# A two-layer graph network: the radial MLP's first layer fed with stacked bf16 pieces through DRAM, its third layer issued inside the edge sums, one record per unit, bias on VectorE

## The chip, the cores and the metric

The kernel runs on one core of one Trainium2 chip. The metric is the device time of one execution in microseconds. The kernel before takes 4214.34 us (median of three runs, 4211.13 to 4217.43).

## What is computed

The network has 6250 nodes with 256 features, and 206,250 directed edges sorted by destination. It has two layers, each added to its input, each behind a layer norm and a ReLU (`h`). The first layer is `x + h @ W_self + segment_sum(h[src] * w) @ W_neighbor + bias`. The second layer weighs what it gathers with the result of a small MLP over 16 numbers per edge, the radial MLP:

```python
r = jax.nn.silu(edge_rbf @ M1)      # 16 -> 64
r = jax.nn.silu(r @ M2)             # 64 -> 64
r = jax.nn.silu(r @ M3)             # 64 -> 64
tpw = (r @ M4).reshape(-1, 4, C)    # 64 -> 4 x 64
x0 = up0[snd]; x1 = up1[snd]        # gathered rows of the source nodes
m0e = tpw[:, 0] * x0 * sh0[:, None] + tpw[:, 3] * jnp.einsum('ecx,ex->ec', x1, sh1) * inv3
msg0 = jax.ops.segment_sum(m0e, rcv, num_segments=n)   # and msg1, three components
```

The messages then go through products with node-wise weights, a polynomial and a batch norm over all nodes.

## The kernel before, in words

Edges are taken in 202 **units** of 1024 (`NU`), each two halves `j` of four groups of 128 edges. The program has five stages: a prologue (layer norm, table `h_tab` of the rows to gather, checks of the index lists), the edge stage of the first layer, a short dense stage between the layers, the edge stage of the second layer, and the final stage.

**The edge stage of the first layer** is where the change is. It sums 166 of the units by gathering: GpSimd issues, for each group of 128 edges, one indirect DMA that fetches 128 rows of 1 KB of `h_tab` (`gather`, L628), eight to a unit; VectorE builds a 128x128 matrix for each group with the edge weight at the edge's destination column (`hot`, L950); TensorE multiplies the two and adds up the unit in a PSUM bank (`sums`, L819), and VectorE adds that bank to the accumulator (`add`, L964). There are two buffers for gathered rows, so the gathers of unit i+2, half j, wait until `sums` has read unit i, half j (semaphore `summed1`). The edges of the other 36 units go another way, by groups of 32 **chunks**: a chunk needs three bf16 matmuls of 343 columns (`chunk`, L828) from matrices that VectorE (`chunk_one`, L971 and L972) and ScalarE (`pieces`, L660) make, VectorE adds the result (`chunk_add`, L983), and at the end of each group TensorE multiplies the matrix so collected with all of `h` (`dense`, L838). The stage has nine groups (loop `k` of `NPER`), each of 18 gathered units, 32 chunks and 22 steps of the radial MLP, and four units behind them (`LEFT`). The tuples `BUILDS`, `STEPS` and `HIS` say how many chunks, MLP steps and blocks of the dense product stand in each of the 18 units: chunks in the first 13 (2, 3, 2, 3, ...), steps in turn 2 and 1 in the first 12, the dense product in the last 5. `TILED` names five units that also carry a tile of 125 nodes of `x + h @ W_self + bias` (L849, L855, L857, L1041, L1048).

**The radial MLP** runs inside this stage, one unit of 1024 edges per step, and its third activation goes to a DRAM table `r_tab` for the second layer. A step `m` has, on TensorE: `first` (L778, four matmuls of 128 columns in fp32 from the transposed attributes `attr_t`, weights `m1_sb` with M1 placed eight times among zeros), `second` (L784, 512 columns, fp32), any chunks that stand there, `third` (L789, 512 columns), the `sums` of that half unit, and a transpose of the attributes for a later step (L771), whose result VectorE copies out of PSUM (`copy_attr`, L997). ScalarE applies Silu after each (L668, L675, L686). `third` writes the same PSUM bank `ZA` as `first`, so it waits until ScalarE has read the first result (`r1_ready`).

SyncE's queue loads, in program order and each behind its own wait: for each unit the source indices (L562, 16 bytes in a piece), the destinations (L568) and the weights (L569), then 64 KB of attributes for a step (L574), tiles of `x` and `h` (L579, L580). ScalarE's queue stores `r_tab` and `x1_tab`. On every engine the order of instructions is that in which the code is written; only semaphores tie the engines together.

## Time and profile before

| | |
|---|---|
| time, median of three runs | 4214.34 us (4211.13 to 4217.43) |
| profiled execution: time / span | 4215.61 us / 4213.8 us |
| prologue, to the first gather | 0 to 60.9 us |
| edge stage of the first layer, first to last gather | 60.9 to 1862.2 us |
| dense stage, to the first gather of the second layer | 1862.2 to 1978.7 us |
| edge stage of the second layer | 1978.7 to 4010.6 us |
| final stage | 4010.6 to 4213.8 us |
| gathers in the two edge stages | 1328 and 1616 |

In the rows below, PE is TensorE, PEld its weight loads, DVE VectorE, ACT ScalarE, POOL GpSimd, and SPq, ACTq the queues from which SyncE and ScalarE issue DMAs. A row of the order of time has the start in us, the length in us, engine and line, operation, output and input, how many instructions it merges, and in brackets the engine's idle time before them with what ended it. An fp32 matmul stands as two records. Merged matmuls overlap with the next row at their end, so the distance from one row's start to the next row's start is what they take of the engine.

### The profile page before, as it was taken

Reading aid. Unit: us, or ns where it says so; the run is one execution under the profiler, and the core shown is the slowest. Engines: PE = TensorE matmul, PEld = TensorE weight load, DVE = VectorE, ACT = ScalarE, POOL = GpSimd, SP = SyncE. Lnnn points to the kernel's source line nnn. Section 1 sums busy time; section 2 is a strip of 40 time slices with the busy share of each in tenths; the row PEclk is TensorE's granted clock in tenths of the full one; section 3 lists DMA queues with packets and bytes.
Section 4 is the critical chain, followed back from the end, with each engine's and each line's share of the span. In section 5 each row is a group of like instructions: output and inputs, shape, how many; then the busy total and the mean of one; then the engine's idle time right before and its main releaser. Section 6 shows DMA issues by size and latency. Waiting matters only on the chain. (4 is left out here: it accounts for less than half of the span.)

```text
span 4213.8 us, 88515 instructions
## 1 busy us (share of the span) xinstructions
PE 3736.1 (89%) x23398; PEld 2830.1 (67%) x23398; DVE 2881.2 (68%) x7520; ACT 2030.8 (48%) x6662; POOL 2868.4 (68%) x3000
## 2 busy tenths in 40 slices
PE   3999998989999999987999999999999999999974
PEld 2676777767676767676666666666666666666654
DVE  6646555554646464645888888888888888888866
ACT  4434333343434343426555555555555555555532
POOL 5676776767676666652777777777777777777712
PEclk9999999999999999999999999999999999999987
DMA  6555555555555454556444445454544454444423
GB/s 206 158 139 155 142 149 145 145 151 140 159 135 160 130 157 135 154 151 233 132 134 132 134 132 134 131 134 132 134 132 134 131 134 132 133 132 132 134 79 116
DMA packets 633403, 596.45 MB, mean 142 GB/s; under 512 B 414102, under 2 KB 485927, under 8 KB 632376
## 3 DMA queue, kind: packets, MB, share of 16 engines
q0 software_dynamic: 142384, 386.86, 32.9%
q1 hardware_dynamic: 453156, 146.30, 14.2%
q10 hardware_dynamic: 37576, 59.98, 4.1%
q8 instruction: 117, 1.92, 0.2%
q14 instruction: 170, 1.39, 0.1%
HBM read 500.61 MB, written 92.25 MB: 141 GB/s over the span
## 5 line engine op out<-in xcount | busy, mean ns | idle before, releaser
L1188 POOL DMA_INDIRECT work<-up_tab,work x1616 | 1539.8, 953 | 497.1 <-issue 450.0
L628 POOL DMA_INDIRECT acc<-h_tab,edge_sb x1328 | 1255.4, 945 | 575.0 <-issue 480.4
L1471 ACT ACTIVATE work<-work 128x64 f32<-128x64 f32 x4848 | 1201.3, 334 | 835.9 <-DMA work<-up_tab,work 835.9
L1499 PE MATMUL ps<-mlp,work 128*128 128x128 f32 x3232 | 763.7, 318 | 151.1 <-DVE work L1544 139.7
L1499 PEld LDWEIGHTS ps<-mlp,work 128*128 128x128 f32 x3232 | 492.4, 192 | 479.7 <-issue 292.5
L1486 PE MATMUL ps<-m_diag,work 128*128 128x512 f32 x1616 | 803.1, 620 | 10.3 <-DMA work<-r_tab 10.3
L819 PEld LDWEIGHTS ps<-work,acc 128*128 128x128 f32 x5312 | 640.4, 193 | 113.3 <-issue 98.0
L819 PE MATMUL ps<-work,acc 128*128 128x128 f32 x5312 | 649.8, 276 | 10.4 <-DVE work L950 10.4
L1502 PE MATMUL ps<-mlp,work 128*128 128x32 f32 x3232 | 628.6, 277 | 0.0
L660 ACT ACTIVATE edge_sb<-edge_sb 128x128 bf16<-128x128 bf16 x867 | 284.6, 391 | 513.4 <-DVE edge_sb L972 491.6
L1501 PE MATMUL ps<-mlp,work 128*128 128x32 f32 x3232 | 497.4, 236 | 0.0
L1502 PEld LDWEIGHTS ps<-mlp,work 128*128 128x128 f32 x3232 | 493.0, 193 | 0.0
L1501 PEld LDWEIGHTS ps<-mlp,work 128*128 128x128 f32 x3232 | 492.9, 193 | 0.0
L950 DVE TENSOR_SCALAR work<-ps,edge_sb 128x128 f32<-128x128 f32 x1328 | 450.8, 403 | 7.8 <-DVE work L1013 1.4
L1486 PEld LDWEIGHTS ps<-m_diag,work 128*128 128x128 f32 x1616 | 279.4, 193 | 208.0 <-issue 197.5
L1542 DVE TENSOR_TENSOR work<-ps,work 128x768 f32<-128x768 f32 x404 | 384.6, 952 | 0.0
L1535 DVE TENSOR_TENSOR work<-work 128x256 f32<-128x256 f32 x404 | 171.9, 426 | 300.4 <-ACT work L1471 295.7
L997 DVE COPY acc<-ps 128x128 f32<-128x128 f32 x202 | 58.9, 292 | 445.5 <-PE ps L771 443.1
L789 PE MATMUL ps<-mlp,m_sb 128*128 128x512 f32 x404 | 229.5, 650 | 128.5 <-ACT mlp L668 128.5
L1539 DVE TENSOR_TENSOR work<-ps,work 128x512 f32<-128x512 f32 x404 | 276.4, 684 | 1.4 <-PE ps L1486 1.3
L1221 DVE TENSOR_TENSOR mlp<-mlp,work 128x512 f32<-128x512 f32 x404 | 260.2, 687 | 0.0
L778 PE MATMUL ps<-acc,m_sb 128*128 128x128 f32 x1616 | 227.0, 284 | 22.9 <-issue 14.8
(241 smaller groups left out, 4055.9 us busy)
## 6 DMA issues: line engine op xcount, KB each, us to landing
r_tab<-acc ACTq DMA_DIRECT2D x202, 256.0 KB
work<-r_tab SPq DMA_DIRECT2D x202, 256.0 KB
work<-up_tab,work POOLq DMA_INDIRECT x1616
acc<-h_tab,edge_sb POOLq DMA_INDIRECT x1328
mlp<-in_edge_attr SPq DMA_DIRECT2D x198, 64.0 KB
h_tab<-work SPq DMA_DIRECT2D x10, 640.0 KB, 6.7
work<-x_tab SPq DMA_DIRECT2D x1, 6400.0 KB, 21.4
x_tab<-mlp ACTq DMA_DIRECT2D x50, 125.0 KB
```

The source lines that it names most:

```text
L628: pool.indirect_dma_start(out=rows_1[:, s, q, :], out_offset=None, in_=h_tab, in_offset=bass.IndirectOffsetOnAxis(ap=idx_1[:, i % 3, q:q + ...
L660: last = nc.scalar.activation(hot_lo[:, c % 2, w, :], hot_lo[:, c % 2, 3, :], ACT.Copy, scale=cols[:, 2 + w, c % GC:c % GC + 1])
L819: mm = nc.tensor.matmul(sums_ps[s][:, half * WU:(half + 1) * WU], rows_1[:, s, q, half * P:(half + 1) * P], hot_u[:, s, q, :], start=(q == ...
L950: last = nc.vector.tensor_scalar(hot_u[:, s, q, :], ps[:, IOTA, 0:WU], rel_1[:, q:q + 1], wgt[:, s, q:q + 1], ALU.is_equal, ALU.mult)
L1188: pool.indirect_dma_start(out=rows_g[:, s, q, :], out_offset=None, in_=table, in_offset=bass.IndirectOffsetOnAxis(ap=idx[:, s, q:q + 1], a ...
L1471: last = nc.scalar.activation(x1s[:, j, v, g, :], rows_g[:, s, q, (v + 1) * C:(v + 2) * C], ACT.Copy, scale=sh[:, s, a:a + 1])
L1486: mm = nc.tensor.matmul(ps[:, 2 * j + two, :], r3[:, s, (2 * j + two) * P:(2 * j + two + 1) * P], m4_diag[:, :, :].rearrange("p h d -> p ( ...
L1499: nc.tensor.matmul(bank[:, 0:4 * W], pair[:, 2, :], hot[:, 1:5, :].rearrange("p a w -> p (a w)"), start=(g == 0), stop=False)
L1501: nc.tensor.matmul(bank[:, 4 * W:5 * W], pair[:, 0, :], hot[:, 0, :], start=False, stop=False)
L1502: mm = nc.tensor.matmul(bank[:, 5 * W:6 * W], pair[:, 1, :], hot[:, 0, :], start=False, stop=(g == G - 1))
L1539: nc.vector.tensor_tensor(to[:, :, 0:6:5, :], t[:, :, 0:2, :], bc(up[:, :, 0, :], 2, 2), ALU.mult)
L1542: nc.vector.tensor_tensor(to[:, :, 1:4, :], bc(t[:, :, 3, :], 2, 3), up[:, :, 1:4, :], ALU.mult)
```

## The change

It has five parts, all in or for the edge stage of the first layer.

1. The attributes come from the host already laid out by feature (128 rows of 512 bytes to a unit). VectorE splits each fp32 number in three bf16 pieces (`split`); SyncE stores them to a new DRAM table `pc_tab`, the first piece three times, the second three times, the last twice, 256 KB to a unit in rows of 256 bytes (`store_cut`), and loads them back as `stack`, 128 partitions of 2 KB, in which a partition holds one feature of one copy (`load_stack`). M1 is split in the same way once, in the prologue. `first` is then two bf16 matmuls of 512 columns that add in PSUM. The transpose and `copy_attr` go away.
2. `third` moves from ahead of the `sums` of its half unit to their middle.
3. Indices, destinations and weights of a unit are one record of 96 bytes a partition, one DMA where there were three (`load_rec`), loaded three units ahead.
4. The tile's bias is added on VectorE to the loaded `x`; its matmul (L855) goes away.
5. The prologue loses the copies of the padded tails of the inputs (the host pads them) and eight loads of M1; it gains 16 small DMAs that place the pieces of M1.

```diff
+NUA = NU + 3
+COPIES = (0, 3, 6, 8)
...
+    pc_tab = nc.dram_tensor("pc_tab", [NUA, COPIES[-1], P, P], BF16).ap()
...
+        stack = [mlp[:, 2048:2560].bitcast(BF16), edge_sb[:, 1120:1632].bitcast(BF16)]
+        pieces_1 = rbf_sb[:, 0:3 * P].bitcast(BF16).rearrange("p (b w n) -> p b w n", b=2, w=3)
+        left_1 = rbf_sb[:, 3 * P:4 * P]
...
-        dsti_1 = edge_sb[:, 896:912].bitcast(I32).rearrange("p (s k) -> p s k", s=2)
-        wgt = edge_sb[:, 912:928].rearrange("p (s k) -> p s k", s=2)
+        rec_1 = flat23[:, 12552:12624].rearrange("p (s k) -> p s k", s=3)
+        rec_i = rec_1.bitcast(I32)
...
-                def load_idx(u, k9, i):
-                    for j in range(2):
-                        sp.wait_ge(got1[(i + 1) % 2][j], k9 * (16 * G))
-                    sp.dma_start(idx_1[:, i % 3, :].rearrange("p (j g) -> p j g", g=G), unit_of(src_u, u)).then_inc(idx_in[i % 3], 16)
-                def load(u, use, i):
-                    s = i % 2
-                    sp.wait_ge(hot1[s], use)
-                    sp.dma_start(dsti_1[:, s, :].rearrange("p (j g) -> p j g", g=G), unit_of(dst_u, u)).then_inc(dst_in[s], 16)
-                    sp.dma_start(wgt[:, s, :].rearrange("p (j g) -> p j g", g=G), unit_of(w_u, u)).then_inc(dst_in[s], 16)
-                def load_attr(w, b, turn):
-                    sp.wait_ge(attr_tp, turn - 1)
-                    sp.dma_start(attr[:, b, :].rearrange("p (j n) -> p j n", j=2), unit_of(a16_u, w)).then_inc(attr_in[b], 16)
+                def load_rec(u, k9, use, i):
+                    if i >= 3:
+                        sp.wait_ge(hot1[(i + 1) % 2], use)
+                        sp.sem_inc(s_turn, 1)
+                        for j in range(2):
+                            sp.wait_ge(got1[(i + 1) % 2][j], k9 * (16 * G))
+                    sp.dma_start(rec_i[:, i % 3, :], row_of(rec, u)).then_inc(rec_in[i % 3], 16)
+                def load_attr(v, c):
+                    if not isinstance(v, int) or v >= 2:
+                        sp.wait_ge(split_done, pz * SPLITS + v - 1)
+                    sp.dma_start(attr[:, c % 2, :], row_of(attr16, v)).then_inc(attr_in[c % 2], 16)
+                def store_cut(v, c):
+                    sp.wait_ge(split_done, pz * SPLITS + v + 1)
+                    for w in range(3):
+                        a, b = COPIES[w:w + 2]
+                        sp.dma_start(pc_tab[ds(v, 1), a:b].rearrange("o c p e -> (o p) c e"),
+                                     bc(pieces_1[:, c % 2, w, :], 1, b - a)).then_inc(cut_out[c % 2], 16)
+                def load_stack(v, k11, c):
+                    sp.wait_ge(cut_out[c % 2], (pz * ((STORES + 1 - c % 2) // 2) + k11 + (c // 2 + 1)) * 48)
+                    sp.sem_inc(s_turn, 1)
+                    if not isinstance(v, int) or v >= 2:
+                        sp.wait_ge(z1_ready, pz * NU + v - 1)
+                    sp.dma_start(stack[c % 2], pc_tab[ds(v, 1)].rearrange("o c (f g) e -> (o c f) (g e)", g=8)).then_inc(stack_in[c % 2], 16)
...
-                            load_idx(start + (k * U + (i + 1)), k * UP + i // 2, i + 1)
-                            load(start + (k * U + i), pz * R1 + k * UP + i // 2, i)
+                            done = k * UP + i // 2 + 1
+                            load_rec(start + (k * U + (i + 3)), done, pz * R1 + done, i + 3)
                             for m in range(V_SUM[i], V_SUM[i + 1]):
-                                load_attr(k * VU + (m + 3), (m + 3) % 2, pz * NU + k * VU + (m + 3))
+                                load_stack(k * VU + (m + 3), k * (VU // 2), m + 3)
+                                store_cut(k * VU + (m + 5), m + 5)
...
-                def turn_attr(b, turn, half):
-                    pe.wait_ge(attr_in[b], half * 16 + 16)
-                    nc.tensor.transpose(ps[:, ZB, 0:P], attr[:, b, :], ident[:, :]).then_inc(attr_tp, 1)
-                def first(turn, r3_before):
-                    pe.wait_ge(attr_copied, turn + 1)
+                def first(b, half, r3_before):
+                    pe.wait_ge(stack_in[b], half * 16 + 16)
                     pe.wait_ge(r3_ready, r3_before)
-                    for q in range(4):
-                        mm = nc.tensor.matmul(ps[:, ZA, q * P:(q + 1) * P], m1_sb[:, q, :], attr_t, start=True, stop=True)
+                    for h in range(2):
+                        mm = nc.tensor.matmul(ps[:, ZA, :], m1_w[:, h, :], stack[b][:, h * 512:(h + 1) * 512], start=(h == 0), stop=(h == 1))
                     mm.then_inc(z1_ready, 1)
 
                 def second(turn):
 
                     pe.wait_ge(r1_ready, turn + 1)
+                    pe.wait_ge(r2_ready, turn)
                     nc.tensor.matmul(ps[:, ZB, :], m2_sb[:, :], r1, start=True, stop=True).then_inc(z2_ready, 1)
...
-                    nc.tensor.matmul(tile_ps[0:TR, :], ones[:, 0:TR], bias_sb[:, :], start=True, stop=False)
                     for b in range(2):
-                        mm = nc.tensor.matmul(tile_ps[0:TR, :], hT[:, b * P:b * P + TR], ws_sb[:, b, :], start=False, stop=(b == 1))
+                        mm = nc.tensor.matmul(tile_ps[0:TR, :], hT[:, b * P:b * P + TR], ws_sb[:, b, :], start=(b == 0), stop=(b == 1))
...
+                                sums(use, k9, i, j, (0, G // 2))
                                 if j < STEPS[i]:
                                     step_b(k, m)
-                                sums(use, k9, i, j)
-                                if j < STEPS[i]:
-                                    step_c(k, m)
+                                sums(use, k9, i, j, (G // 2, G))
                                 if j == 0 and i in TILED:
...
-                def copy_attr(turn, z1):
-                    dve.wait_ge(attr_tp, turn + 1)
-                    dve.wait_ge(z1_ready, z1)
-                    nc.vector.tensor_copy(attr_t, ps[:, ZB, 0:P]).then_inc(attr_copied, 1)
+                def split(v, k11, c):
+                    b = c % 2
+                    n = pz * SPLITS + v
+                    dve.wait_ge(attr_in[b], (pz * ((LOADS + 1 - b) // 2) + k11 + (c // 2 + 1)) * 16)
+                    dve.wait_ge(cut_out[b], (pz * ((STORES + 1 - b) // 2) + k11 + c // 2) * 48)
+                    nc.vector.tensor_copy(pieces_1[:, b, 0, :], attr[:, b, :]).then_inc(split_step, 1)
+                    dve.wait_ge(split_done, n)
+                    dve.wait_ge(split_step, n * 3 + 1)
+                    nc.vector.tensor_tensor(left_1, attr[:, b, :], pieces_1[:, b, 0, :], ALU.subtract).then_inc(split_step, 1)
+                    dve.wait_ge(split_step, n * 3 + 2)
+                    nc.vector.tensor_copy(pieces_1[:, b, 1, :], left_1).then_inc(split_step, 1)
+                    dve.wait_ge(split_step, n * 3 + 3)
+                    nc.vector.tensor_tensor(pieces_1[:, b, 2, :], left_1, pieces_1[:, b, 1, :], ALU.subtract).then_inc(split_done, 1)
...
+                    nc.vector.tensor_tensor(xt_in[0:TR, :], xt_in[0:TR, :], bias_sb[0:TR, :], ALU.add).then_inc(tile_xb, 1)
...
-                                        turn = pz * NU + k * VU + (V_SUM[i] + j + 2)
-                                        copy_attr(turn + 1, turn + 1)
+                                        m = V_SUM[i] + j + 6
+                                        split(k * VU + m, k * (VU // 2), m)
...
+    three = np.stack([src.astype(np.int32), dst.astype(np.int32), weight.astype(np.float32).view(np.int32)])
+    laid["edge_records"] = three.reshape(3, NU, 2, P, G).transpose(1, 3, 0, 2, 4).reshape(NU, P, 24)
+    rbf = padded("edge_attr_16", 0.0).reshape(NU, 2, P, 2, 2, R).transpose(0, 5, 4, 1, 3, 2).reshape(NU, P, P)
+    laid["edge_attr_16"] = np.concatenate([rbf, np.zeros((NUA - NU, P, P), rbf.dtype)])
```

TensorE, the first step of the first unit of a group, before (L778 is `first`, L784 `second`, L789 `third`, L819 the sums of the half unit, L771 the transpose):

```order
L778 MATMUL ps<-acc,m_sb 128x128 [waits r3_ready,attr_copied]
L778 MATMUL ps<-acc,m_sb 128x128 x3
L784 MATMUL ps<-mlp,m_sb 128x512 [waits r1_ready]
L789 MATMUL ps<-mlp,m_sb 128x512 [waits r2_ready]
L819 MATMUL ps<-work,acc 128x128 [waits added1_0,hot1_0]
L819 MATMUL ps<-work,acc 128x128 x7
L771 MATMUL ps<-ident,mlp 128x128 [waits attr_in1]
```

The same place now (L791 is `first`, L798 `second`, L803 `third`, L828 the sums):

```order
L791 MATMUL ps<-mlp,m_w 128x512 [waits r3_ready]
L791 MATMUL ps<-mlp,m_w 128x512
L798 MATMUL ps<-mlp,m_sb 128x512 [waits r2_ready]
L828 MATMUL ps<-work,acc 128x128 [waits added1_0,hot1_0]
L828 MATMUL ps<-work,acc 128x128 x3
L803 MATMUL ps<-mlp,m_sb 128x512 [waits r2_ready,r1_ready]
L828 MATMUL ps<-work,acc 128x128 x4
```

Five fp32 matmuls of 128 columns have become two bf16 ones of 512, and four matmuls of the sums now stand between `second` and `third`.

SyncE's queue, the second unit of a group, which has one step and a tile, before:

```order
L562 ISA [waits got1_11,got1_10]
L562 DMA edge_sb<-in_src 128x2x4
L568 DMA edge_sb<-in_dst 128x2x4 [waits hot1_1]
L569 DMA edge_sb<-in_edge_weight 128x2x4
L573 REGISTER_ALU
L574 ISA [waits attr_tp]
L574 DMA mlp<-in_edge_attr 128x2x64
```

and now (L555 is the record, L577 the stack, L568 the three stores, L561 the attributes):

```order
L555 ISA [waits hot1_1,got1_11,got1_10]
L555 DMA acc<-in_edge_records 128x24
L573 ISA
L576 ISA [waits cut_out1]
L577 DMA edge_sb<-pc_tab 128x1024 [waits z1_ready]
L565 REGISTER_ALU
L568 ISA [waits split_done]
...
L561 ISA [waits split_done]
L561 DMA mlp<-in_edge_attr 128x128
```

A step's DMAs have become five for one, and the load of the stack stands behind the record's wait for both halves of the unit's gathers.

VectorE, between the matrices for the next unit's first half and the first chunk, before (L950 the matrices, L997 `copy_attr`, L971 and L972 the chunk):

```order
L950 TENSOR_SCALAR work<-ps,edge_sb 128x128 x3
L995 ISA
L996 REGISTER_ALU [waits attr_tp]
L997 COPY acc<-ps 128x128 [waits z1_ready]
L969 ISA
L971 TENSOR_SCALAR edge_sb<-ps,edge_sb 128x128 [waits chunk_ps]
```

and now (L953, L1002 to L1009 `split`, L974):

```order
L953 TENSOR_SCALAR work<-ps,edge_sb,acc 128x128 x3
L1000 ISA
L1001 ISA [waits attr_in0]
L1002 CAST rbf_sb<-mlp 128x128 [waits cut_out0]
...
L1005 TENSOR_TENSOR rbf_sb<-mlp,rbf_sb 128x128 [waits split_step]
...
L1007 CAST rbf_sb<-rbf_sb 128x128 [waits split_step]
...
L1009 TENSOR_TENSOR rbf_sb<-rbf_sb 128x128 [waits split_step]
...
L974 TENSOR_SCALAR edge_sb<-ps,edge_sb 128x128 [waits chunk_ps]
```

One copy has become four dependent operations, behind waits for a load and for a store.

## Rows read from the trace of the kernel before

**Rows 1.** Busy time by stretch: start:end, length, engines, clock, DMA share, GB/s

```profile
60.90:1862.20 1801.30, 1636.74 (x10924) 1290.93 (x10925) 1000.16 (x2966) 675.43 (x1519) 1255.44 (x1328) 1.00 0.53 147
484.90:595.30 110.40, 101.10 (x632) 74.99 (x632) 69.86 (x201) 49.03 (x120) 75.61 (x80) 1.00 0.58 159
```

**Rows 2.** The gathers of the first layer: durations, idle time before them

```profile
L628 POOL DMA_INDIRECT acc<-h_tab,edge_sb x1328: 940/946/1030, 60.9 to 1861.2; - x190
  issue: 480.4, 1241
  PE ps L819: 92.4, 80
```

**Rows 3.** GpSimd in order of time, two gathers in sequence and one behind a stop

```profile
887.49 0.95 POOL L628 DMA_INDIRECT acc<-h_tab,edge_sb  x1 [0.30 <-issue]
888.75 0.94 POOL L628 DMA_INDIRECT acc<-h_tab,edge_sb  x1 [0.30 <-issue]
890.87 0.94 POOL L628 DMA_INDIRECT acc<-h_tab,edge_sb  x1 [1.18 <-PE ps L819]
```

**Rows 4.** The gathers of the second layer

```profile
L1188 POOL DMA_INDIRECT work<-up_tab,work x1616: 942/946/1166, 1978.7 to 4009.6; - x180
```

**Rows 5.** TensorE in order of time, two steps of one unit

```profile
884.38 1.16 PE L778 MATMUL ps<-acc,m_sb 128*128 128x128 f32 x8
885.38 1.02 PE L784 MATMUL ps<-mlp,m_sb 128*128 128x512 f32 x2
887.15 1.12 PE L789 MATMUL ps<-mlp,m_sb 128*128 128x512 f32 x2 [0.75 <-ACT mlp L668]
888.11 1.95 PE L819 MATMUL ps<-work,acc 128*128 128x128 f32 x16
889.89 0.27 PE L771 MATMUL ps<-ident,mlp 128*128 128x128 f32 x1
890.00 0.60 PE L828 MATMUL ps<-edge_sb 128*128 128x343 bf16 x3
890.55 1.16 PE L778 MATMUL ps<-acc,m_sb 128*128 128x128 f32 x8
...
893.32 1.13 PE L789 MATMUL ps<-mlp,m_sb 128*128 128x512 f32 x2 [0.31 <-ACT mlp L668]
```

**Rows 6.** Waits of TensorE, whole stage

```profile
PE ps L789 <- ACT mlp L668: 128.5, 200, 0.8
```

**Rows 7.** VectorE by line: count, busy us, mean ns

```profile
L997 DVE COPY acc<-ps 128x128 f32<-128x128 f32 x202 | 58.9, 292 | 445.5 <-PE ps L771 443.1 <-issue 2.4
L1005 DVE TENSOR_SCALAR work<-work 32x128 int32<-32x128 int32 x10 | 2.2, 217 | 0.3
L1034 DVE TENSOR_TENSOR edge_sb<-edge_sb 128x32 f32<-128x32 f32 x10 | 1.9, 192 | 0.3
```

**Rows 8.** DMA queues, 400 to 1600 us: packets, MB, share of 16 engines' time

```profile
q1 hardware_dynamic: 136168, 18.32, 9.7%
q10 hardware_dynamic: 23340, 39.24, 9.3%
```

**Rows 9.** Loads of 256 KB by SyncE: KB, median us from issue to landing

```profile
mlp<-h2t_tab SPq DMA_DIRECT2D x13, 256.0 KB, 3.1
```

**Rows 10.** The last tiles of the stage, in order of time

```profile
1853.53 0.70 PE L855 MATMUL ps<-bias_sb,ones 128*125 128x256 f32 x2 [1.96 <-DVE acc L1041]
1855.24 1.91 PE L784 MATMUL ps<-mlp,m_sb 128*128 128x512 f32 x2
...
1856.36 0.34 SPq L580 DMA_DIRECT2D acc<-h_tab  x1
...
1860.57 0.43 PE L849 MATMUL ps<-ident,acc 125*128 125x125 f32 x2 [0.28 <-DMA acc<-h_tab]
...
1876.31 0.42 DVE L1048 TENSOR_TENSOR mlp<-acc,ps 125x256 f32<-125x256 f32 x1 [4.40 <-PE ps L857]
```

**Rows 11.** The start of the stage: the first gather that stopped

```profile
82.58 0.94 POOL L628 DMA_INDIRECT acc<-h_tab,edge_sb  x1 [1.87 <-PE ps L819]
```

209 lines of the change are left out of this document (108 added, 101 removed).

## The prediction

> **What bounds the kernel now.** I read the page's stretches first. The edge stage of the first layer is 1801.3 us, and in it TensorE is busy for 1636.7 us, 91% [rows 1]. That looks like a stage bound by TensorE alone. The next view is GpSimd's gathers: 1328 of them start between 60.9 and 1861.2 us [rows 2]. In order of time they follow each other at 1.25 us (0.95 us of work and 0.30 us between two) unless something stops them [rows 3]. 1327 such distances are 1658.8 us, the whole is 1800.3 us, so the gathers stood still for 141.6 us, and where the profile names a cause it is `sums` on TensorE, which still had to read the buffer [rows 2, 3]. So two engines are close: TensorE sets the pace now, and GpSimd would need 1659 us for the stage if nothing stopped it. The gathers of the second layer show that GpSimd really can be the bound: 1616 of them in 2030.9 us, 1.2575 us each, stops included [rows 4].
>
> The stops come in the units with chunks. From 484.9 to 595.3 us there are 80 gathers, ten units, so a pair of units (one with two MLP steps, one with one step and three chunks) takes 22.08 us [rows 1], where GpSimd needs 20.0. There are about six such pairs in each of nine groups.
>
> **TensorE after the change.** Prices are distances between starts [rows 5]. `first` takes 1.00 us (884.38 to 885.38). Three bf16 matmuls of 343 columns take 0.55 us, 0.53 ns a column, so two of 512 take 0.55 us: 0.45 us saved. The transpose takes 0.11 us, saved. TensorE waits 0.75 us before `third`, or 0.31 us where a chunk stands between, for ScalarE's Silu [rows 5]; in all 128.5 us over 200 steps [rows 6]. Half of the sums (0.89 us) now stands there, so I take the wait as gone; if it is not covered, this part comes back. The bias matmul (256 fp32 columns, half of `third`'s 0.96 us) is 0.48 us, 50 times. A pair saves 3 x 0.56 + (0.75 + 0.75 + 0.31) + 0.48 = 4.0 us and needs 18.1 us. A group saves 22 x 0.56 + 128.5 / 9 + 5 x 0.48 = 29 us of about 196, and GpSimd needs 18 x 10 = 180. All of TensorE's saving together is about 260 us; only the first 16 us a group can be cashed, for then GpSimd is the bound.
>
> **VectorE.** `copy_attr` goes (0.29 us [rows 7]). The four operations of `split` are not in the trace. The nearest: a subtraction of 32 columns takes 0.19 us [rows 7] and one of 256 columns 0.42 us [rows 10], so 0.29 us for 128; a copy is between 0.22 us (128 integers, SBUF to SBUF) and 0.29 us (from PSUM) [rows 7]. Sum 1.02 to 1.16 us; I take 1.1. VectorE is busy 69.9 us in five pairs [rows 1], 14.0 a pair; after, 14.0 + 3 x (1.1 - 0.29) + 0.42 for the bias = 16.8 us of 20. It fits, but it is the next engine behind. The waits in `split` (for attributes and for the store two steps earlier) have about a step of lead, some 6 us, and behind them are only work for the next unit and the next chunk, each made one ahead.
>
> **The DMA engines.** A pair uses 0.58 x 110.4 x 16 / 5 = 205 us of engine time out of 320 at the new pace [rows 1]. SyncE's packets (queue q1) cost 0.097 x 19200 / 136168 = 13.7 ns each at 135 bytes, ScalarE's stores (q10) run at 39.24 MB in 1786 us, 22 GB/s for one engine [rows 8]. A step adds a store of 1024 packets of 256 bytes, 14.0 us by the first price, and a load of 256 KB in 2 KB rows, 11.9 us by the second. A pair adds 3 x 25.9 = 78 us and loses 1664 small packets, 23 us: 260 of 320, 81%. So it is not the bound by these prices. The price of a 256-byte packet written to DRAM is not in the trace: its lower bound is 13.7 ns, its upper 76 ns (ScalarE's packets of 1.7 KB [rows 8]). I take 14 to 20, since it is far nearer in size to the first. The engines are full at 33 ns (217.7 + 3072 packets = 320).
>
> The Trainium skill (DMA: Bandwidth & Descriptors, Specifications) says that transfers below 512 bytes are read, modified and written back; it speaks against the 256-byte rows of `pc_tab`. If that doubles a packet's time, the pair would need 303 of 320 us, nearly full, and the time would move towards the first rival below. No row here shows a store of such rows.
>
> **The new round trip.** In SyncE's order the load of the stack for step m+3 stands behind the record's wait for both halves of unit i, and step m+1, in the second half of the same unit, needs it. So there is a loop over two units: four gathers 5.0, landing, issue of record and stack 0.8, landing of the stack, then `first`, `second`, `third` and the sums 0.55 + 1.0 + 0.96 + 1.78 = 4.3, which release the gathers of unit i+2. Without landings that is 10.1 us of 20; the landings may take 9.9 us together. A load of 256 KB lands in 3.1 us [rows 9]; late in this stage a 125 KB load issued by 1856.70 is there at 1860.57, 3.9 us [rows 10]. Twice 3.9 is 7.8: it fits with 2 us to spare.
>
> **The sum**, against the profiled execution of 4215.6 us:
> - The gathers. At 1.25 us throughout they give back 141.6 us; at the second layer's 1.2575 us, 1327 take 1668.7 and give back 131.7. I take the latter, since that stage has the small hiccups of a stage that GpSimd bounds: -131.7.
> - The start of the stage. Now the first stop, 1.57 us, is at 82.58 us [rows 11]. After, attributes must be loaded, split, stored (3 us) and loaded again (3.1 us) before the first `first`, some 6 us later, of which TensorE's shorter steps regain a part: +5 (0 to +8).
> - The prologue: four small operations on VectorE's chain, 0.2 us each, +0.8. The 16 DMAs on ScalarE's queue fit under VectorE's checks, and the removed tail copies were under them too: 0.
> - The end of the stage: its last tiles form a chain of loads [rows 10], and TensorE will be less far behind the last gathers: -3 (0 to -8).
>
> -131.7 + 5 + 0.8 - 3 = -129 us. On the median of 4214.3 us, 1.3 us below the profiled execution, that is **4085 us**. The likeliest case's own range is 4066 (no hiccup, no start cost, the whole end) to 4112 (TensorE or VectorE late in a part of the pairs).
>
> **The rivals.**
> - *The round trip or VectorE binds in the chunk pairs.* The DMA engines go from 58% to over 80% busy, and landings of 3.1 to 3.9 us were seen at the lower load. With 10.9 us for both landings, or VectorE at 21 us a pair by its waits, a pair takes 21 us: 54 us over 54 pairs, 4140 us. For it: three engines would be over 80% and tied in order. Against it: every buffer has a step of lead. Chance 0.22.
> - *VectorE's copies stop GpSimd.* If each of 404 copies from SBUF to SBUF held GpSimd up for its 0.2 us, the gathers would take 81 us longer: 4166 us. Against it: no gather of this stage is longer than 1.03 us although such copies exist (the integer operations of 0.22 us) [rows 2, 7], though they are only a few dozen. Chance 0.08. The Trainium skill (SBUF — State Buffer, Who interferes with whom) states this rule, that a VectorE copy in its two-port mode locks GpSimd out of the port it needs to write descriptors; by it the time would be this rival's.
> - *Slower: the 256-byte stores fill the DMA engines.* At 50 ns a packet a pair needs 217.7 + 153.6 = 371 us of engine time, 23.2 us; six pairs and 60 us are 199 us a group against 196 now, and as a whole about +40 us: 4255 us. It decides from 44 ns, where a pair takes its present 22.08 us. Against it: 13.7 ns in the only rows of small packets. Chance 0.09, with all else that would lose time, such as TensorE's clock: behind a wait of 1.96 us two matmuls took 1.91 us instead of 1.02 [rows 5, 10], and TensorE will now wait for gathers; at 18 of 20 us it can lose 2 us a pair for nothing.
> - *No change*: the stops were not TensorE's doing. Against it stands the named releaser [rows 2, 3]. Chance 0.03.
> - My forecast: 0.58.
>
> **How the numbers follow.** The range of 8 in 10 takes the likeliest case and most of the first rival: 4064 to 4160 us. A measurement of this kernel tells 0.2% (8 us) from no change. The first two rivals and the forecast are all faster, 0.88; same 0.03; slower 0.09.
>
> **What would show it.** Right: distances of 1.25 to 1.26 us between nearly all gathers of the first layer, with stops only at the start; TensorE waiting for gathers or the stack, no longer for L668; the stage 1660 to 1680 us long; the second layer as before. Wrong: gathers stopped behind `sums` in each chunk pair, with TensorE waiting for the stack (round trip) or for VectorE (its in-order waits); gathers longer than 0.95 us (the copies); DMA share near 1.0 in the chunk units (the stores).

## The result, and the profile after

| | before | after | ratio (95%) |
|---|---|---|---|
| time, median | 4212.74 us (4 runs) | 4285.88 us (4 runs, 4268.85 to 4299.13) | 1.0171 [1.0145, 1.0198] |
| profiled execution | 4215.6 us | 4294.4 us | |
| its span | 4213.8 us | 4292.3 us | |

The change makes the kernel 1.7% slower. The forecast was 4085 us, and slower had a chance of 0.09. The whole loss lies in the edge stage of the first layer, as the lengths below show. The first view is busy time by stretch, columns as in [rows 1]: the stage up to 1900 us (its last gather starts at 1943.8), 110 us in its middle, and the second layer's edge stage.

```profile
62.00:1900.00 1838.00, 1524.59 (x9169) 1202.11 (x9170) 1150.53 (x3576) 661.30 (x1503) 1223.29 (x1292) 0.92 0.69 197
490.00:600.00 110.00, 88.14 (x465) 65.03 (x464) 73.40 (x223) 44.15 (x108) 70.67 (x75) 0.90 0.75 210
2060.00:4100.00 2040.00, 1893.35 (x11295) 1368.15 (x11296) 1651.09 (x4037) 1203.74 (x4849) 1536.32 (x1616) 0.99 0.49 132
```

TensorE is now busy for 83% of the stretch instead of 91%, at a granted clock of 0.92 instead of 1.00. GpSimd starts 75 gathers in 110 us where 80 took 110.4 [rows 1]. The gathers themselves answer to [rows 2]:

```profile
L651 POOL DMA_INDIRECT acc<-h_tab,acc x1328: 940/946/1066, 61.4 to 1943.8; - x190
  issue: 426.4, 1226
  PE ps L828: 228.6, 102
```

One gather lasts as long as before. What grew is GpSimd's standstill behind `sums` (L828), from 92.4 to 228.6 us; its other idle time ("issue") fell from 480.4 to 426.4. The distance from the first gather to the last grew from 1800.3 to 1882.4 us: 82 us, against 78.5 us more span. The second layer's gathers take 2027.3 us from first to last, 3.6 less than before. So the question is what made `sums` late. TensorE's waits in the stage up to 1900 us (who waits, for whom, us in total, times, longest), to be read against [rows 6]:

```profile
PE ps L859 <- DMA acc<-h_tab: 227.0, 44, 7.5
PE ps L791 <- DMA mlp<-pc_tab: 21.9, 2, 21.0
PE ps L791 <- issue: 18.7, 8, 2.8
PE ps L803 <- ACT mlp L691: 17.5, 31, 3.6
PE ps L838 <- ACT edge_sb L683: 16.6, 15, 1.9
PE ps L828 <- DVE work L953: 8.3, 7, 1.3
PE ps L791 <- DMA edge_sb<-pc_tab: 5.2, 4, 1.8
```

The wait for the Silu ahead of `third` fell from 128.5 to 17.5 us, as forecast. The stack is nearly always there: 21.0 of its 27 us are one wait at the start. Instead TensorE waits at L859, which is `tile_a`, the transposes of a 125-row tile of `h_tab` that `load_tile` brings. Before, that wait was worth 3 us:

```profile
PE ps L849 <- DMA acc<-h_tab: 3.3, 3, 2.4
```

SyncE's own waits in the stage:

```profile
SPq L552 <- DVE work L953: 592.9, 96, 12.6
SPq L554 <- DMA acc<-h_tab,acc: 233.4, 76, 10.1
SPq L568 <- DVE rbf_sb L1009: 78.7, 57, 3.6
```

SyncE has time left, but spends it at the head of each unit: L552 and L554 are `load_rec`, which in unit i waits until VectorE has made the indicator (`hot`, the matrices with the edge weights) of unit i and until the gathers of unit i have landed. L568 is `store_cut`, which waits for `split`. One tile in order of time (start, duration):

```profile
802.15 0.37 SPq L555 DMA_DIRECT2D acc<-in_edge_records  x1
...
802.86 0.33 SPq L577 DMA_DIRECT2D edge_sb<-pc_tab  x1
...
803.48 1.87 SPq L568 DMA_DIRECT2D pc_tab<-rbf_sb  x3
...
805.69 0.37 SPq L561 DMA_DIRECT2D mlp<-in_edge_attr  x1
...
806.33 0.32 SPq L582 DMA_DIRECT2D acc<-in_x  x1
...
806.75 0.44 SPq L583 DMA_DIRECT2D acc<-h_tab  x1
...
813.09 0.44 PE L859 MATMUL ps<-ident,acc 125*128 125x125 f32 x2 [4.86 <-DMA acc<-h_tab]
...
814.14 3.24 PE L828 MATMUL ps<-work,acc 128*128 128x128 f32 x16
```

The record goes out when its wait ends, at 802.15. The step's five transfers follow, and the tile's second load is issued 4.6 us later and lands 6.3 us after its issue. TensorE has stood for 4.9 us, and its next 16 matmuls of `sums` take 3.24 us instead of the 1.95 us of [rows 5]. Two stretches, while the train is issued and behind the wait, show the granted clock and the DMA share (the third and the second column from the end):

```profile
802.00:808.00 6.00, 6.00 (x38) 4.22 (x36) 4.51 (x14) 3.96 (x10) 4.59 (x5) 1.00 1.02 278
813.00:818.00 5.00, 4.91 (x26) 4.52 (x27) 3.22 (x10) 0.28 (x1) 1.08 (x2) 0.66 0.24 76
```

While the tile's load is issued the 16 DMA engines are full (1.02), though over the whole stage their share is 0.69. Behind the wait the granted clock is 0.66: for part of these 5 us it stood at the lower of its two levels (1.2 GHz). GpSimd then stops, where [rows 3] had 1.18 us:

```profile
818.20 0.94 POOL L651 DMA_INDIRECT acc<-h_tab,acc  x1 [3.82 <-PE ps L828]
```

### The profile page after: what moved, and what is told of

Its sections match the earlier page's. It is cut to its first block and busy times, and to the rows that moved or that the text cites. A ratio compares the mean times of both kernels' runs of the same rounds, so it can differ in the third digit from the quotient of the medians.

```text
span 4292.3 us, 89678 instructions
## 1 busy us (share of the span) xinstructions
PE 3663.9 (85%) x21884; PEld 2776.5 (65%) x21884; DVE 3047.8 (71%) x8185; ACT 2026.8 (47%) x6662; POOL 2867.4 (67%) x3000
## 5 line engine op out<-in xcount | busy, mean ns | idle before, releaser
L651 POOL DMA_INDIRECT acc<-h_tab,acc x1328 | 1257.9, 947 | 655.0 <-issue 426.4
L828 PEld LDWEIGHTS ps<-work,acc 128*128 128x128 f32 x5312 | 744.5, 211 | 194.0 <-issue 173.7
L828 PE MATMUL ps<-work,acc 128*128 128x128 f32 x5312 | 752.1, 294 | 12.7 <-DVE work L953 8.3
L953 DVE TENSOR_SCALAR work<-ps,edge_sb,acc 128x128 f32<-128x128 f32 x1328 | 450.5, 402 | 9.7 <-DVE edge_sb L948 2.2
L986 DVE TENSOR_TENSOR acc<-acc,ps 128x343 f32 x288 | 148.8, 517 | 259.4 <-PE ps L838 238.4
L967 DVE TENSOR_TENSOR acc<-acc,ps 128x256 f32 x166 | 69.8, 421 | 267.3 <-PE ps L828 171.4
L803 PE MATMUL ps<-mlp,m_sb 128*128 128x512 f32 x404 | 223.2, 634 | 19.3 <-ACT mlp L691 19.0
```

Source lines behind the costliest of these rows:

```text
L651: pool.indirect_dma_start(out=rows_1[:, s, q, :], out_offset=None, in_=h_tab, in_offset=bass.IndirectOffsetOnAxis(ap=rec_i[:, i % 3, q:q + ...
L828: mm = nc.tensor.matmul(sums_ps[s][:, half * WU:(half + 1) * WU], rows_1[:, s, q, half * P:(half + 1) * P], hot_u[:, s, q, :], start=(q == ...
L953: last = nc.vector.tensor_scalar(hot_u[:, s, q, :], ps[:, IOTA, 0:WU], rel_1[:, q:q + 1], rec_1[:, r, 16 + q:17 + q], ALU.is_equal, ALU.mult)
```

## The experiments

Theory Q, the queue: SyncE issues in order, so a load that stands behind the record's wait and behind a train of four or five issues comes late for the step or tile of its own unit; a late load stops TensorE, late sums stop GpSimd. Rivals: T, the traffic of 1024 packets of 256 bytes a step makes the landings late, in whatever order they are issued; R, the record's wait alone is at fault; D, the new chain of split, store, load and `first` is too long.

"Length" is first to last gather; "stops" is GpSimd's time behind `sums`; "loads" is TensorE's time behind the tile, stack and attributes up to 20 us behind the last gather, rounded (in the kernels with the stack 20 to 23 us of it are one wait at the start); clock and DMA share are of 62 to 1700 us. Each ratio is to runs of the kernel before on the same chip, where it took 4219 to 4232 us; between chips the ratios are the safer comparison.

| kernel | us | ratio to before | length | stops | loads | clock | DMA |
|---|---|---|---|---|---|---|---|
| before | 4213 | 1 | 1800.3 | 92.4 | 3 | 1.00 | .54 |
| after | 4285.9 | 1.0171 [1.0145, 1.0198] | 1882.4 | 228.6 | 264 | .92 | .69 |
| tile first | 4132.5 | 0.9789 [0.9773, 0.9806] | 1720.4 | 69.5 | 149 | .97 | .77 |
| record last | 4278.6 | 1.0128 [1.0107, 1.0148] | 1864.6 | 213.6 | 252 | .92 | .71 |
| tile a unit ahead | 4235.7 | 1.0016 [1.0002, 1.0031] | 1803.3 | 156.0 | 187 | .96 | .73 |
| store once | 4400.6 | 1.0399 [1.0375, 1.0422] | 1985.9 | 335.9 | 344 | .92 | .61 |
| double store | 4288.7 | 1.0129 [1.0106, 1.0153] | 1865.3 | 171.3 | 212 | .95 | .83 |
| tile from ScalarE | 4153.4 | 0.9832 [0.9815, 0.9848] | 1724.1 | 53.6 | 108 | .98 | .77 |
| tile first, record last | 4102.2 | 0.9714 [0.9697, 0.9730] | 1686.9 | 32.2 | 100 | .97 | .78 |
| steps, tile, record | 4104.9 | 0.9717 [0.9690, 0.9744] | 1687.4 | 25.7 | 91 | .98 | .78 |
| tile first, third ahead | 4172.8 | 0.9888 [0.9861, 0.9914] | 1756.4 | 71.8 | 76 | .98 | .76 |
| before, third inside | 4112.5 | 0.9738 [0.9722, 0.9754] | 1684.1 | 19.2 | 13 | .99 | .58 |
| all but the stack | 4110.8 | 0.9716 [0.9691, 0.9742] | 1693.1 | 30.7 | 64 | .99 | .54 |
| + transfers alone | 4397.1 | 1.0420 [1.0396, 1.0445] | 1986.4 | 320.6 | 263 | .94 | .68 |
| + same, tile first | 4356.5 | 1.0328 [1.0310, 1.0346] | 1946.4 | 276.9 | 233 | .94 | .69 |
| + same, tile first, record last | 4079.5 | 0.9655 [0.9639, 0.9671] | 1661.5 | 22.5 | 34 | 1.00 | .79 |
| + same, behind the tile | 4165.4 | 0.9866 [0.9844, 0.9887] | 1752.8 | 75.6 | 104 | .98 | .76 |
| no stack, tile first, record last | 4081.0 | 0.9649 [0.9630, 0.9667] | 1660.1 | 24.1 | 22 | 1.00 | .55 |

**Where the tile and the record stand.** In SyncE's unit the order is record, steps, tile. The first two kernels change one place each: tile, record, steps; and steps, tile, record.

```diff
+                            if i in TILED: load_tile(...)
                             load_rec(start + (k * U + (i + 3)), done, pz * R1 + done, i + 3)
                             for m in ...: load_stack; store_cut; load_attr
-                            if i in TILED: load_tile(...)
```

> The changed kernel with one edit: in a unit that carries a tile, SyncE issues the tile's two loads ahead of the record, the stack, the stores and the attributes, not behind them. Theory Q (the tile loads are late because of their place in SyncE's queue): TensorE's waits for the tile (227 us in 44 waits in the changed kernel's edge stage) vanish, its clock recovers from 0.92 to near 1.0, the gathers run at 1.25 to 1.26 us but for the start, and the whole takes 4080 to 4120 us. Rival T (the new traffic of 512 KB a step makes every landing late, and with it the stage): the waits move to the stack, the records or the sums, and the time stays over 4200 us. Rival C (TensorE's clock falls because the engine now has any gaps at all): the clock stays at 0.92 to 0.95 and the time at 4180 us or more.

> The changed kernel with one edit: the record's load, which waits for the gathers and for the edge matrices, goes to the end of the unit's DMAs, behind the stack, the stores, the attributes and the tile. Theory Q1 (within the queue it is the record's wait that makes the tile late): the waits for the tile fall to a small part of 227 us, and the time is 4080 to 4150 us. Theory Q2 (it is the train of five DMAs of the step ahead of the tile, some 4 us to issue, and their 256 KB of small packets): most of the waits stay, and the time is over 4200 us.

Moving one function ahead turns 1.7% lost into 2.1% won, but the forecast was 4080 to 4120 us with the wait gone and the clock near 1.0: 4132.5 us and 0.97 came, and TensorE's wait for the tile is only halved. Moving the record alone behind gives next to nothing, since the tile still stands behind the train: R falls as the only cause. The tile's wait with the tile first:

```profile
PE ps L859 <- DMA acc<-h_tab: 106.4, 40, 4.7
```

How long a late tile takes can be read from SyncE's and TensorE's rows: from the start of its second issue to the matmul that waited for it, between 100 and 1700 us. The median is 6.3 us in the changed kernel (38 tiles) and 8.3 us with the tile first (37 tiles). So the tile's load starts earlier but takes longer. With the tile first it goes out right behind the two trains of the unit before (issued from 659.57 to 666.45 us in one place, the tile's loads at 666.72 and 667.13), in the changed kernel behind one. To this extent T may be right; what else lengthens it is not shown.

**A unit earlier still.** The tile is loaded in the unit before its own, behind that unit's record and ahead of its steps.

> The changed kernel with the tile's two loads issued a whole unit earlier, right behind the record's load of the unit ahead of the one that carries the tile. With the loads only first in their own unit, 99 us of waits for the tile were left (38 waits of 2.6 us) and the gathers took 1720 us where 1659 is the floor. Theory Q (the loss is the tile's place in SyncE's queue, which itself runs with the unit): the waits for the tile go under 10 us, gathers within 1660 to 1690 us, 4080 to 4115 us. Rival T (traffic): no faster than 4125 us, with waits moved to the stack, the records or chunks. Rival C (the clock falls on any gap): TensorE's granted clock in the stage stays at 0.96 or less.

It missed. The time, the waits that moved to the stack and the clock of 0.96 are what rivals T and C had said; that order matters in spite of them is shown only by the last runs below. The tile's wait all but went, but the stack became late instead, although no more is issued:

```profile
PE ps L791 <- DMA edge_sb<-pc_tab: 89.5, 34, 3.8
PE ps L791 <- DMA mlp<-pc_tab: 84.4, 20, 20.8
PE ps L859 <- DMA acc<-h_tab: 13.3, 4, 6.8
```

So it isn't the tile as such. SyncE now also waits for the end of the tile before it (52.9 us in 40 waits), and the stack of a unit with two steps stands behind that wait and the tile's two loads. Which of these makes the stack late was not separated.

**Fewer bytes or more of them, on that kernel.** Once the three pieces are stored by one transfer (384 packets instead of 1024) and the stack is put together by eight loads; once the third piece is stored ten times instead of twice (2048 packets), with as many issues.

```diff
-                    for w in range(3): ... sp.dma_start(pc_tab[v, a:b], bc(pieces_1[:, c % 2, w, :]))
+                    sp.dma_start(pc_tab[v] ..., pieces_1[:, c % 2, :, :])
...
+                        for q in range(COPIES[w], COPIES[w + 1]): sp.dma_start(stack[c % 2][q * R:(q + 1) * R, :], one)
```

> The kernel with the tile's loads a unit ahead, and each bf16 piece stored once, in one DMA of 384 packets of 256 bytes in place of three DMAs with 1024; the stack is filled by eight loads of 16 partitions each. A step so writes 160 KB less but issues nine DMAs in place of five. Theory Q: within 10 us of the kernel with three stores, because GpSimd bounds the stage; somewhat slower if SyncE's nine issues of 0.35 us a step make the queue late again. Rival T (the stores' packets cost time): at least 20 us faster.

> The kernel with the tile's loads a unit ahead, and the third piece stored ten times in place of two: 2048 packets of 256 bytes a step in place of 1024, in the same three DMAs; the stack reads what it read. It prices the store's packets. By 13.7 ns a packet the DMA engines go from some 0.8 to 0.95 busy in the chunk units, and the time rises by 0 to 40 us (theory Q). If a packet costs 30 ns or more, the engines are more than full there and the time rises by 100 us or more (rival T).

Fewer bytes but ten issues a step instead of five: 165 us slower, at the lowest DMA share of the kernels with the stack. Both theories missed it. The step's eight loads now take SyncE 4 us, and TensorE waits for the last of them:

```profile
809.85 3.96 SPq L577 DMA_DIRECT2D mlp<-pc_tab  x8
818.41 1.04 PE L791 MATMUL ps<-mlp,m_w 128*128 128x512 bf16 x2 [6.51 <-DMA mlp<-pc_tab]
```

That is in line with the queue, but all eight loads also have to land, and no run separates that. The plain test of the packets, the same five transfers with 384 of them, has no result: five of the eight copies would never be written. Twice the packets and no more issues: 53 us slower, between the 0 to 40 of Q and the 100 of T. There the traffic does cost something, at a share of .83: TensorE waits 199 us for the stack instead of 174, and GpSimd's time between gathers grows from 419 to 462 us.

**Late tile in the kernel before.** 

> The kernel before with one edit: SyncE issues a tile's loads one place later, behind the index load of the next unit, which waits for all gathers of the tile's own unit. Nothing of the change is in it. Theory Q (a late tile by itself stops TensorE and lets its clock fall): TensorE waits for the tile in most of 45 places, the clock in the stage falls below 0.97, and the time rises by 40 to 200 us over the kernel before. Rival T: a late tile costs little by itself, under 15 us.

4229.58 us, ratio 0.9993 [0.9983, 1.0002]; TensorE waited 5 us for the tile. The expectation missed, because the edit makes nothing late: between 100 and 1700 us the tile is issued a median of 10.2 us ahead of its matmul instead of 11.0. It tells only how much slack was there, and what a late tile costs in the kernel before stays untested.

**The tile from another queue.** ScalarE loads the next tile behind its store of the last.

> The tile's two loads are issued by ScalarE, right behind its store of the tile before, and SyncE's queue keeps only the record and the five transfers of a step. Queue theory (whatever stands last in SyncE's queue comes late, the rest is as in the changed kernel): TensorE's 227 us of waiting for the tile (44 long waits) falls under 20, and with two issues fewer in the queue the time is at or a little below that of the kernel with the tile first: 4100 to 4135. Rival ScalarE: its two more issues a tile delay the Silus; TensorE's wait for them grows from 17.5 to over 60 us and the time is 4150 to 4190. Rival traffic (DMA share, not order, makes landings late): tile wait stays above 150 us, time 4250 or more.

4153.4 us, in the range of the rival: SyncE is relieved, but the waits for ScalarE's products (L801, L836) are 62 and 47 us, and the tile's is still 69 us, where under 20 was forecast. It is no better than the tile first.

**Both places.**

> In SyncE's unit: tile, then the steps, then the record, so that the wait on the gathers and the indicator no longer stands ahead of the stack. Queue theory: the stack comes sooner than with tile, record, steps (4133 us), TensorE's waits for it (43 us) halve, and the time is 4100 to 4130. Rival record: the record, now behind the steps' waits on the split and on z1, comes late, VectorE's indicator and the gathers wait for it: 4150 to 4200.

> In SyncE's unit: the steps, then the tile for the next unit, then the record, so that the tile stands behind no wait for gathers, and the stack neither. Queue theory: TensorE's 77.8 us (40 waits) for the tile falls under 30 and the stage, where GpSimd waits for the sums only 32 us as it is, shortens by 15 to 40: 4065 to 4095. Rival floor: GpSimd's issue already paces the stage (its 32 us is all that is left to give), the freed time turns up elsewhere: 4095 to 4105.

4102 and 4105 us: no difference. The second missed its range and met that of its rival. Its stage is still 27 us longer than the shortest in the table: 13 us of that are GpSimd's waits for the record, 2 us its stops behind `sums`, and 12 us the gathers' own time and the idle time between them that has no named cause.

**Parts of the change.** The third layer inside the sums alone; the same undone in the kernel with the tile first; and all of the change but the stack (and but the fifth part, the prologue).

```diff
+                                sums(use, k9, i, j, (0, G // 2))
                                 if j < STEPS[i]: step_b(k, m)
-                                sums(use, k9, i, j)
+                                sums(use, k9, i, j, (G // 2, G))
```

> The kernel before with one part of the change alone: the third layer between the two halves of the sums. Prediction's own step: the 128.5 us (200 waits) that TensorE stood before third for the Silu go, up to 50 of them come back as waits of turn_attr or of the sums for GpSimd; ratio 0.970 to 0.985, 4085 to 4150. If the round trip or GpSimd holds the stage anyway, 0.99 to 1.00, and the part was worth nothing.

> The changed kernel with the tile first, with the third layer put back ahead of the sums. If in that kernel TensorE's chain sets the pace, its wait for the Silu comes back (200 waits of some 0.5 us) and the time is 4200 to 4240. If SyncE's queue (landings) sets the pace, TensorE has slack where it waits for the stack and the tile, and the time is 4133 to 4160.

> The changed kernel without its first-layer part: third inside the sums, one record a unit and the bias on VectorE, but the attributes turned by TensorE and the first layer in float32 as before; SyncE issues one transfer a step instead of five. Queue theory: the loss of the change lies wholly in the first-layer part, so this is near the kernel with the third layer alone inside the sums (4112 us), a little below for the bias product that TensorE no longer makes (some 0.4 us for 49 tiles): 4085 to 4115. Rival record: the record's wait on the indicator and the gathers ahead of attributes and tile is itself a part of the loss: 4150 to 4250.

Moving the third layer is worth 2.6% by itself: 1800.3 to 1684.1 us between first and last gather. The record and the bias add nothing measurable. Everything that was lost, a ratio of 1.0171 against 0.9716, came with the part on the stack. But even without it the tile waits 47 us, since the record's wait stands ahead of it: it is issued a median of 5.2 us ahead of its matmul (32 late tiles). Put back ahead in the kernel with the tile first, the third layer costs 1%, and the wait for the Silu is there again (150.3 us); 4172.8 us lies between the two forecast ranges, and neither forecast holds.

**The transfers alone.** Into the kernel without the stack come the stack's transfers: in each step three stores of a constant (1024 packets of 256 bytes) and one load of 256 KB, ahead of the attributes and the tile. Nothing is computed from them, and no engine but SyncE is touched.

```diff
                             for m in range(V_SUM[i], V_SUM[i + 1]):
+                                extra_load(k * VU + (m + 1), k * (VU // 2), m + 1)
+                                extra_stores(k * VU + (m + 3), m + 3)
                                 load_attr(...)
```

> The kernel without the stack (4111 us), with the stack's transfers alone put back ahead of the attributes and the tile: in each step three stores of constants of the same packets and one load of 256 KB of them, which nothing uses. What the engines compute is as without the stack. Queue theory: four issues and a wait for the store's landing stand ahead of the tile in each of three steps of a tiled unit, TensorE's wait for the tile (some 5 us in all) grows to 60 to 220 us and the time is 4150 to 4290. Rival data path (the loss comes from the chain split, store, load, first, not from the queue): the tile wait stays below 20 us, 4105 to 4130. Rival landings (traffic slows the gathers): time above 4150 with GpSimd's issue time, not its wait for sums, grown.

> The same transfers, with the tile's loads ahead of the record and of them. Queue theory: the tile's wait falls to below half of that of the run with the tile behind, and the time to 4110 to 4140. Rival landings: same time as with the tile behind.

286 us lost with no work added to any computing engine: D is not needed for a loss of this size. The size and the victim were missed. Now it is the attributes that stand last in a step (up to 1980 us):

```profile
PE ps L797 <- DMA mlp<-in_edge_attr: 187.6, 82, 7.9
PE ps L877 <- DMA acc<-h_tab: 66.7, 37, 3.6
```

These kernels therefore show what transfers ahead of a wanted load can do, not the changed kernel's loss over again: there the attributes were loaded further ahead. With the tile first, the tile's wait all but went, the attributes' grew to 226 us, and 41 us came back, not the 260 or so of the forecast. Up to here T could still be true. The next two keep the traffic and change the places: the record last (tile, steps, record), and the extra transfers last (record, attributes, tile, extra).

> The extra transfers alone, with the order tile, steps, record, so that SyncE's 950 us of waiting for the indicator (a record for a later unit) stand ahead of neither attributes nor tile. Queue theory (a wait at the head of the unit and then the train behind it make the last load late): TensorE's 226 us for the attributes and 67 us for the tile fall below 60 together, GpSimd's wait for sums from 316 to below 60, time 4110 to 4150. Rival traffic (the landings themselves are slow behind 1024 small packets a step, whatever the order): above 4280.

> The extra transfers alone, issued last in the unit (record, attributes, tile, then the extra ones). Queue theory: nothing that TensorE waits for stands behind them but the next unit's record, for which nobody waits long; 4110 to 4150. Rival traffic: the same traffic in the same unit, above 4280.

The first is 318 us faster than the same transfers with the record first (better than its forecast), and the fastest kernel but for a tie. As the cause of the loss T falls. TensorE's waits in that kernel:

```profile
PE ps L797 <- DMA mlp<-in_edge_attr: 20.8, 17, 7.9
PE ps L877 <- DMA acc<-h_tab: 11.6, 4, 5.8
```

The view of GpSimd in order of time:

```profile
885.59 0.95 POOL L654 DMA_INDIRECT acc<-h_tab,edge_sb  x1 [0.30 <-issue]
886.84 0.95 POOL L654 DMA_INDIRECT acc<-h_tab,edge_sb  x1 [0.30 <-issue]
888.09 0.94 POOL L654 DMA_INDIRECT acc<-h_tab,edge_sb  x1 [0.30 <-issue]
```

and its stretch from 400 to 1600 us:

```profile
400.00:1600.00 1200.00, 1157.85 (x7876) 941.70 (x7875) 731.69 (x2181) 493.73 (x1113) 907.47 (x960) 1.00 0.80 223
```

960 gathers in 1200 us are 1.25 us each: next to nothing stops GpSimd, at a DMA share of 0.80 and a full clock. What the record's place does is one unit of lead. `load_rec` in unit i waits for the indicator and the gathers of unit i. Ahead of the steps, it holds back transfers that TensorE needs in this unit; behind them, they follow the wait of unit i-1, which was met a unit earlier. The rows show it: between 100 and 1700 us the tile is issued a median of 11.5 us ahead of its matmul and never late, where it was 5.5 us with the transfers ahead of it (32 late tiles); for the attributes the medians are 7.5 and 4.6 us. With the extra transfers last instead, the wait for the tile (80 us) and for the attributes (24 us) stays, and the kernel is 1.3% faster than the one before but 1.5% slower than without the transfers: the expectation of 4110 to 4150 missed by 15.

The chain D costs little: with the same transfers and the same order, the kernel with the stack has a ratio of 0.9714 and this one 0.9655. These 0.6% are all that the split, the data's way through DRAM and `first` from the stack cost together.

> No stack and no extra transfers, order tile, attributes, record in SyncE's unit. Queue theory: as with the extra transfers in this order (4079) or a little below, since traffic was free there: 4065 to 4080. Rival order: with the attributes turned by TensorE the wait of their loads for the turn before now stands ahead of the record, which comes late without a train to fill the time: 4085 to 4115.

4081.0 us, a microsecond outside the forecast and the same as 4079.5 within the runs: with loads in an order that gives them lead, 1024 small packets and 256 KB a step are free. This is also the version to keep: it beats the kernel before by 3.5%, and the best with the stack (4102 us, 2.9%) by some 0.6%, with the first layer in float32 and no table of pieces.

## Why the prediction was wrong, by its own steps

- **What bounds the kernel** was right. GpSimd's floor was put at 1668.7 us for the 1327 distances; 1661.5 and 1660.1 us were measured where `sums` stopped it for 22.5 and 24.1 us only. The gain of 131.7 us is there to be had: the stage became 140 us shorter, and 4081 us is 146 us under the kernel before on its chip. But it took another order of SyncE's queue, and the stack had no part in it. That 4081 lies so near the forecast of 4085 says nothing for the changed kernel, whose stage grew by 82 us.
- **The step that failed** is "The new round trip". It followed SyncE's order from the record's wait to the stack, and stopped there. `load_tile` stands behind both in the same unit, and TensorE wants the tile in the middle of that unit: wait, 4.6 us of train, 6.3 us of landing. The sum has no term for it; what stood there was a wait of 237 us over the stage. Its price is the run with the tile first: 1.0171 against 0.9789, 161 us of 4213. The record's wait ahead of everything is another 0.75% (0.9789 against 0.9714 with the record behind). The same section gave two landings 3.1 to 3.9 us each; the late tiles' median was 6.3 us. The rows of a wait that was nearly nothing (L849, 3 us) had been passed over because it cost nothing.
- **`third` inside the sums** was right. The wait went (128.5 to 17.5 us), and alone the part gives 2.6%, 112 us.
- **The stack's first layer** does what was said on TensorE: `first` takes 0.43 us between starts (818.53 to 818.96) where 0.55 was taken. It is worth nothing, since a kernel without it reaches GpSimd's floor too.
- **VectorE** was right in size. The four operations of `split` take 0.22, 0.29, 0.23 and 0.29 us (medians), 1.03 together; 1.1 was taken.

```profile
L1002 DVE CAST rbf_sb<-mlp x203: 210/216/469, 63.4 to 1883.7; 128x128 bf16<-128x128 f32 x102
L1005 DVE TENSOR_TENSOR rbf_sb<-mlp,rbf_sb x203: 291/292/358, 63.8 to 1884.0; 128x128 f32<-128x128 f32 x102
L1007 DVE CAST rbf_sb<-rbf_sb x203: 226/226/378, 64.1 to 1884.3; 128x128 bf16<-128x128 f32 x102
L1009 DVE TENSOR_TENSOR rbf_sb<-rbf_sb x203: 291/293/349, 64.4 to 1884.6; 128x128 bf16<-128x128 f32 x102
```

- **The DMA engines** were right as a verdict, low in price. Forecast was a share of 0.81 in the pairs with chunks; in the fast kernel with the same transfers it was 0.87 over five such pairs (640 to 740 us) and 0.80 over the stage, and the engines were no bound.

```profile
640.00:740.00 100.00, 97.70 (x626) 75.14 (x625) 70.96 (x206) 49.68 (x122) 75.62 (x81) 1.00 0.87 248
```

  A step's added transfers cost more than priced. SyncE's queue, 400 to 1600 us, with them and without:

```profile
q1 hardware_dynamic: 246187, 97.43, 33.4%
```

```profile
q1 hardware_dynamic: 67480, 20.33, 7.4%
```

  26.0% of 19200 us for 178707 packets are 28 ns a packet, mean of the 256-byte stores and the load's rows. The added 77.1 MB are 147 steps of 512 KB, so a step took 34 us of engine time where 25.9 was priced. If the load is left at its 11.9 us, the stores come to 22 ns a packet, an estimate, just above the 14 to 20 ns that was taken. The Trainium skill (DMA: Bandwidth & Descriptors, Specifications) has transfers below 512 bytes read, modified and written back; a price above the first bound is in line with that, and no run separates the two kinds of packet. It changed no time here.
- **The start** was +5 us; the gather behind the first long stop starts at 89.50 us instead of 82.58, 6.9 us later, within the 0 to 8 given. **The end** was -3 us and did not come: from the last gather of the first layer to the first of the second it is 117.1 us, before 117.5.
- **The rivals.** "VectorE's copies stop GpSimd" fell: 406 casts from SBUF to SBUF and gathers of 946 ns at the median, as before, none over 1.07 us. The rule of the Trainium skill (SBUF — State Buffer, Who interferes with whom) has no trace in these gathers. The casts themselves took up to 0.47 us at a median of 0.22; what lengthened some of them is not shown. The rival on the slower side had the wrong mechanism: the DMA engines are full for the 6 us of a train (1.02), but not over the stage, and the same transfers in a better order cost nothing. It named in passing what went along with the right one: TensorE's clock. In after, 4584 matmuls of `sums` between 62 and 1700 us were busy for 646.5 us, 0.141 us each; in the last kernel 0.129. At that price the sums alone lost 54 us to the clock.

```profile
L828 PE MATMUL ps<-work,acc 128*128 128x128 f32 x4584 | 646.5, 293 | 9.8 <-DVE work L953 8.3 <-DMA acc<-h_tab,acc 1.5
```

```profile
L815 PE MATMUL ps<-work,acc 128*128 128x128 f32 x5200 | 671.7, 276 | 40.7 <-DMA acc<-h_tab,edge_sb 29.2 <-DVE work L947 11.2
```

  How much of after's loss is the stand itself and how much the slower clock behind it was not separated by a run. In the kernels with the stack and the better order the tile still costs TensorE 70 to 80 us, where 12 us are left without the stack. What the rows show is less lead: the late tiles are issued a median of 6.5 and 7.2 us ahead of their matmul there, against 11.5 and 10.8 us for all tiles without the stack, of which none was late. In those two kernels SyncE waits 294 and 261 us for the split; that this wait takes the lead away was not tested by itself.

## What to carry to other kernels

When a change adds transfers to an in-order queue, list everything that stands behind them in the same unit, with the moment at which each is needed, loads that cost nothing so far first of all. A wait at the head of a queue's unit should belong to the unit before: put the transfer that waits longest behind those that are wanted soonest. Measure the lead (from a load's issue to the instruction that uses it), not only the place: a load that is first in its unit can still land late right behind the transfers of the unit before. Before paying for a faster engine, see how far the other parts of the change reach the floor by themselves.

## What was not expected of the hardware

- A share of 0.80 for the DMA engines with 1024 packets of 256 bytes in each step cost no time and left the gathers at a median of 946 ns and 1.25 us from start to start. At 2048 packets a step and 0.83 the time between gathers grew by 43 us in all.
- Ten issues a step instead of five went with 165 us more although the bytes fell: one issue takes SyncE 0.32 to 0.44 us in the rows above, three stores 1.87 us, eight loads 3.96 us.
- The same 125 KB load took a median of 5.2 us from issue to use in the kernel without the stack's transfers, 6.3 us behind one step's train of them and 8.3 us behind the two of the unit before (late tiles, 100 to 1700 us).
- One late load of 4.9 us made the 16 matmuls behind it 1.3 us longer. Over all kernels of the table the granted clock went with the waits for loads: 0.92 to 0.94 from 233 us of them up, 0.95 to 0.98 from 76 to 212, 0.99 to 1.00 at 64 and less.
